# Three whole-table heads instead of two, and VectorE folds the gathered rows before TensorE adds them

### Which function is being tuned?

```python
def _pk(x, Wq_pk, pk_keys):
    q = (x @ Wq_pk).reshape(b, n, P, HEADS, DIM_KEY).transpose(2, 0, 1, 3, 4)
    sim = jnp.einsum('pbnhd,pkhd->pbnhk', q, pk_keys)      # 64 keys a side
    scores, idx = jax.lax.top_k(sim, 16)
    score = (scores[0][..., :, None] + scores[1][..., None, :]).reshape(b, n, HEADS, 256)
    ...
    final_scores, pk_idx = jax.lax.top_k(score, 16)
    final_indices = jnp.take_along_axis(index, pk_idx, axis=-1)
    return (jax.nn.softmax(final_scores, axis=-1), final_indices)
kv_scores, indices = _pk(x, Wq_pk, pk_keys)
ind = indices + offsets[None, None, :, None]
k = jnp.einsum('bnhk,bnhkd->bnhd', kv_scores, keys_table[ind])
v = jnp.einsum('bnhk,bnhkd->bnhd', kv_scores, values_table[ind])
sim = jnp.where(causal, jnp.einsum('bihd,bjhd->bhij', q, k), neg)
out = jnp.einsum('bhij,bjhd->bhid', jax.nn.softmax(sim, axis=-1), v)
```

### Which lines change?

`DENSE` goes from 2 to 3, so batches 1 to 7 gather 5 heads and do 3 over the whole table; an odd number of gathered heads makes one pair of `kT` half gathered and half dense. In batches 1 to 7 VectorE adds rows 8 to 15 of a unit to rows 0 to 7 after the weighting, and TensorE adds 8 instead of 16. The steps of the next batch's dense heads are spread anew, with a preparing part of its own, 4 units long. `FARHEADS`, the number of heads in one look-up, goes from 3 to 2, and four small tiles share room with others.

```diff
-FARHEADS = 3
-DENSE = 2
+FARHEADS = 2
+DENSE = 3
...
-DENSE_AT = 6
-DENSE_REST = DENSE_STEPS * DENSE_AT // UNITS
+PREP_UNITS = 4
+DENSE_AT = [None, 7] + [5] * (B - 2)
+DENSE_REST = [None, 56, 38] + [33] * (B - 3)
...
+ROUTES_PREP = NORM_STEPS + ROUTE_STEPS // 2
+FOLD_AT = 0.7
...
-        look = sb("look", [P, FARHEADS * NEAR * NCAND])
+        look = sb("look", [P, ROWS * NKEY])
-        o_now = sb("o_now", [P, HEADS * D])
-        oT = sb("oT", [P, 4, P])
+        o_now, oT = prob[:, 0, :], probT[:, 0, :, :]
-        comb = sb("comb", [P, 2, TPB, EXP])
-        ymix = sb("ymix", [P, TPB, D])
+        comb = NM["sq"][:, 0, :].rearrange("p (i j e) -> p i j e", i=2, j=TPB)
+        ymix = NM["xc"]
...
-                    if u > 0 and u % 2 == 0:
-                        of = (b, j, hd // 2 - 1) if hd > 0 else (b, j - 1, n // 2 - 1)
+                    if u > 0 and hd % 2 == 0:
+                        of = (b, j, hd // 2 - 1) if hd > 0 else (b, j - 1, pairs(b) - 1)
                         chores.append((TURN_AT, lambda: turn_kT(*of)))
+                    chores.append((FOLD_AT, lambda: fold(b, j, hd)))
                     chores.append((1.0, lambda: add_up(b, j, hd)))
...
-            at = 22
+            at = 20
...
+            def dense_lines(b):
+                at, n = DENSE_AT[b], DENSE_STEPS - DENSE_REST[b + 1] - DENSE_PREP
+                return ((dense(b, DENSE_STEPS - DENSE_REST[b], DENSE_STEPS), evenly(DENSE_REST[b], at) + [0] * (UNITS - at)),
+                        (dense(b + 1, 0, DENSE_STEPS - DENSE_REST[b + 1]),
+                         [0] * at + evenly(DENSE_PREP, PREP_UNITS) + evenly(n, UNITS - at - PREP_UNITS)))
...
             def add_up(b, j, hd):
                 m = unit(b, j, hd)
-                pe.wait_ge(weighed, m + 1)
+                if opening(b):
+                    pe.wait_ge(weighed, m + 1)
+                else:
+                    pe.wait_ge(folded, m - UNITS0 + 1)
                 pe.wait_ge(*bank0_free[0])
-                for k in range(TOPK):
+                n = TOPK if opening(b) else TOPK // 2
+                for k in range(n):
                     last = mm(bank[0][:, 0:2 * D], idf[:], rows[:, slot_of(b, j, hd), k, :],
-                              start=(k == 0), stop=(k == TOPK - 1))
+                              start=(k == 0), stop=(k == n - 1))
...
+            def fold(b, j, hd):
+                if opening(b):
+                    return
+                slot, n = slot_of(b, j, hd), TOPK // 2
+                dve.wait_ge(weighed, unit(b, j, hd) + 1)
+                tt(rows[:, slot, 0:n, :], rows[:, slot, 0:n, :], rows[:, slot, n:TOPK, :], ALU.add).then_inc(folded, 1)
```

More of the change, by code:

```diff
@@ L158, in program @@
         fposf = bestf[:, 0:HEADS, :]
-        look = sb("look", [P, FARHEADS * NEAR * NCAND])
-        assert FARHEADS * NEAR * NCAND >= max(ROWS * NKEY, GATHER * NEAR * NNEAR)
+        look = sb("look", [P, ROWS * NKEY])
+        assert ROWS * NKEY >= max(FARHEADS * NEAR * NCAND, GATHER * NEAR * NNEAR)
         sim2 = look[:, 0:ROWS * NKEY].rearrange("p (r k) -> p r k", r=ROWS)
@@ L283, in program @@
         routed = sem("routed")
-        weighed, w_ready = sem("weighed"), sem("w_ready")
+        weighed, folded, w_ready = sem("weighed"), sem("folded"), sem("w_ready")
         summed, kv_sb, kT_ps, kT_sb = (sem(x) for x in ("summed", "kv_sb", "kT_ps", "kT_sb"))
@@ L336, in slot_of, with pairs, pair_width @@
         def slot_of(b, j, hd):
-            return (j * HEADS + hd if opening(b) else UNITS0 + j * GATHER + hd) % SLOTS
+            return unit(b, j, hd) % SLOTS
         def rows_in(b, j, hd):
-            if opening(b):
-                return 16 * TOPK * ((j * HEADS + hd) // SLOTS + 1)
-            return (b - 1) * (16 * TOPK * UNITS // SLOTS) + 16 * TOPK * ((UNITS0 + j * GATHER + hd) // SLOTS + 1)
+            return 16 * TOPK * (unit(b, j, hd) // SLOTS + 1)
+        def pairs(b):
+            return (heads(b) + 1) // 2
+        def pair_width(b, c):
+            return D * min(2, heads(b) - 2 * c)
         def pair(b, j, c):
-            return j * 4 + c if opening(b) else (b - 1) * (TPB * GATHER // 2) + (TPB * 4 + j * (GATHER // 2) + c)
+            return j * 4 + c if opening(b) else (b - 1) * TPB * pairs(b) + TPB * 4 + j * pairs(b) + c
         def passes(b, h):
@@ L368, in schedule @@
                      load_wg, store):
-            weigh, add_up, turn_kT = sums
+            weigh, fold, add_up, turn_kT = sums
             def route_tile(t):
@@ L430, in batch @@
                     chores = [(WEIGH_AT[q], lambda q=q: weigh(b, j, hd, q)) for q in range(len(WEIGH_AT))]
-                    if u > 0 and u % 2 == 0:
-                        of = (b, j, hd // 2 - 1) if hd > 0 else (b, j - 1, n // 2 - 1)
+                    if u > 0 and hd % 2 == 0:
+                        of = (b, j, hd // 2 - 1) if hd > 0 else (b, j - 1, pairs(b) - 1)
                         chores.append((TURN_AT, lambda: turn_kT(*of)))
+                    chores.append((FOLD_AT, lambda: fold(b, j, hd)))
                     chores.append((1.0, lambda: add_up(b, j, hd)))
                     weave(lines, u, chores)
-                turn_kT(b, TPB - 1, n // 2 - 1)
+                turn_kT(b, TPB - 1, pairs(b) - 1)
             def many(*stages):
@@ L467, in schedule @@
             n_first = 2 * NORM_STEPS + (2 * TPB - 1) * ROUTE_STEPS
-            at = 22
+            n_routes = (TPB - 1) * ROUTE_STEPS + NORM_STEPS
+            at = 20
             batch(0, (first_tower(), paced(weights, UNITS0)),
@@ L471, in schedule @@
                   (many(route_norm(2), *(route_tile(t) for t in range(2 * TPB, 3 * TPB - 1))),
-                   [0] * at + evenly(NORM_STEPS + (TPB - 1) * ROUTE_STEPS, UNITS0 - at)),
-                  (dense(1, 0, DENSE_STEPS - DENSE_REST), [0] * at + evenly(DENSE_STEPS - DENSE_REST, UNITS0 - at)))
+                   [0] * at + evenly(ROUTES_PREP, PREP_UNITS) + evenly(n_routes - ROUTES_PREP, UNITS0 - at - PREP_UNITS)),
+                  (dense(1, 0, DENSE_STEPS - DENSE_REST[1]),
+                   [0] * at + evenly(DENSE_PREP, PREP_UNITS)
+                   + evenly(DENSE_STEPS - DENSE_REST[1] - DENSE_PREP, UNITS0 - at - PREP_UNITS)))
             load_wg(0)
@@ L478, in schedule @@
                        (OUT_STEPS, 20), turn(1), (EXPERTS_STEPS, 30), turn(2)]
-            rest = evenly(DENSE_REST, DENSE_AT) + [0] * (UNITS - DENSE_AT)
-            begin = [0] * DENSE_AT + evenly(DENSE_STEPS - DENSE_REST, UNITS - DENSE_AT)
+            def dense_lines(b):
[3 more added lines that the diff above has]
+                         [0] * at + evenly(DENSE_PREP, PREP_UNITS) + evenly(n, UNITS - at - PREP_UNITS)))
             for b in range(1, B - 2):
+                at = DENSE_AT[b]
                 batch(b, (tower(b), paced(weights, UNITS)),
-                      (routing(b), evenly(TPB * ROUTE_STEPS + NORM_STEPS, UNITS)),
-                      (dense(b, DENSE_STEPS - DENSE_REST, DENSE_STEPS), rest),
-                      (dense(b + 1, 0, DENSE_STEPS - DENSE_REST), begin))
+                      (routing(b), evenly(ROUTE_STEPS, at) + evenly(ROUTES_PREP, PREP_UNITS)
+                       + evenly(n_routes - ROUTES_PREP, UNITS - at - PREP_UNITS)),
+                      *dense_lines(b))
                 store(b - 1)
@@ L489, in schedule @@
             batch(b, (tower(b), paced(weights, UNITS)),
-                  (route(B - 1, TPB - 1), evenly(ROUTE_STEPS, DENSE_AT) + [0] * (UNITS - DENSE_AT)),
-                  (dense(b, DENSE_STEPS - DENSE_REST, DENSE_STEPS), rest),
-                  (dense(b + 1, 0, DENSE_STEPS - DENSE_REST), begin))
+                  (route(B - 1, TPB - 1), evenly(ROUTE_STEPS, DENSE_AT[b]) + [0] * (UNITS - DENSE_AT[b])),
+                  *dense_lines(b))
             store(b - 1)
             last = attend(B - 1, TPB - 1, (ao_h, B * TPB - 1))
-            batch(B - 1, (tower(B - 1), paced(weights[:-1], (TPB - 1) * GATHER) + [5, 5, ATTEND_STEPS - 10] + [0] * 3),
-                  (dense(B - 1, DENSE_STEPS - DENSE_REST, DENSE_STEPS), rest),
-                  (last, [0] * (TPB - 1) * GATHER + [0, 0, 0, 2, 2, 0]))
+            batch(B - 1, (tower(B - 1), paced(weights[:-1], (TPB - 1) * GATHER) + [5, 5, ATTEND_STEPS - 10] + [0] * (GATHER - 3)),
+                  (dense(B - 1, DENSE_STEPS - DENSE_REST[B - 1], DENSE_STEPS),
+                   evenly(DENSE_REST[B - 1], DENSE_AT[B - 1]) + [0] * (UNITS - DENSE_AT[B - 1])),
+                  (last, [0] * (TPB - 1) * GATHER + [0] * (GATHER - 2) + [2, 2]))
             store(B - 2)
@@ L567, in _ @@
                     sp.wait_ge(acc_ps, d * (PER_TAB * per_batch) + PER_TAB * (g + 1))
-                    swap = g * PER_TAB // CHUNKS % 2
+                    swap = (GATHER + g * PER_TAB // CHUNKS) % 2
                     for x in range(2):
@@ L624, in fetch @@
                     ).then_inc(landed[slot], 16)
[L626 to L630, removed]
+            for b in range(B):
```

(39 more changed lines are left out.)

### What does the profiler show before the change?

The page is one execution under the profiler, slowest core; times in us unless marked ns, Lnnn a source line. Parts: engine busy times, 40 slices in busy tenths (PEclk is TensorE's granted clock), DMA queues, the critical chain, the costliest instruction groups (busy, mean ns, idle before and its releaser), DMA issues.

```text
span 4808.4 us, 63620 instructions
## 1 busy us (share of the span) xinstructions
PE 3793.1 (79%) x18018; PEld 2394.0 (50%) x18229; DVE 2836.4 (59%) x10375; ACT 2397.9 (50%) x6614; POOL 3252.1 (68%) x3222
## 2 busy tenths in 40 slices
PE   4698889996889678976898578966897788856656
PEld 3344455463556445654465345644564455534523
DVE  4466676358754777458754975477745641353165
ACT  1345445573556446654565355644565455644321
POOL 1277675477777777777777777777777777777700
PEclk9899899997889789988999798978988898977776
DMA  1011111121222212221222122221222222211200
GB/s 25 17 52 49 47 50 45 43 75 48 53 59 73 56 51 60 73 61 45 60 71 65 49 56 60 74 55 50 62 72 60 54 62 72 59 49 51 59 1 1
DMA packets 240293, 255.34 MB, mean 53 GB/s; under 512 B 183521, under 2 KB 184193, under 8 KB 239938
## 3 DMA queue, kind: packets, MB, share of 16 engines
q0 software_dynamic: 102400, 209.92, 15.8%
q1 hardware_dynamic: 129090, 31.86, 3.0%
q10 hardware_dynamic: 8448, 9.44, 0.6%
HBM read 249.93 MB, written 1.05 MB: 52 GB/s over the span
## 4 chain that ended last, share of the span: by engine, by line
PE 33%; POOL 24%; DVE 23%; issue 10%; ACT 6%; DVEq 3%; DMA 0%; POOLq 0%; ACTq 0%
POOL rows L621 24%; PE bank L730 7%; DVE mwork L1774 4%; PE bank L697 4%; PE bank L685 4%; PE bank L823 3%; ACT rows L1106 3%; PE bank L813 3%; DVE mwork L1780 2%; DVE mwork L1771 2%; DVE xzg L1728 1%; PE bank L1015 1%; PE bank L865 1%; DVE look L1611 1%; PE bank L955 1%
## 5 line engine op out<-in xcount | busy, mean ns | idle before, releaser
L621 POOL DMA_INDIRECT rows<-in_kv_table,ids_now x3200 | 3231.8, 1010 | 1240.8 <-issue 978.6
L1106 ACT ACTIVATE rows<-rows,w_ring 128x128 f32<-128x128 f32 x3200 | 1005.4, 396 | 211.6 <-DMA rows<-in_kv_table,ids_now 210.0
L730 PEld LDWEIGHTS bank<-rows,idf 128*128 128x128 f32 x6400 | 779.2, 200 | 78.8 <-issue 64.3
L730 PE MATMUL bank<-rows,idf 128*128 128x128 f32 x6400 | 790.2, 284 | 18.0 <-ACT rows L1106 12.2
L823 PE MATMUL bank<-weight,tab 128*128 128x512 f32 x896 | 490.8, 631 | 0.6
L1674 DVE TENSOR_REDUCE negmax<-bank 128x1 f32<-128x128 f32 (+3 forms) x256 | 125.7, 491 | 549.2 <-PE bank L866 545.8
L813 PE MATMUL bank<-part,pick 128*128 128x512 bf16 x1231 | 379.5, 415 | 68.5 <-ACT weight L1164 52.8
L1113 ACT ACTIVATE k_now<-bank 128x64 f32<-128x64 f32 x200 | 44.8, 224 | 748.1 <-PE bank L730 748.1
L1258 ACT ACTIVATE mwork<-dt,negA 128x512 f32<-128x512 f32 x256 | 183.9, 720 | 462.3 <-DVE mwork L1774 386.0
L1164 ACT ACTIVATE weight<-bank 128x512 f32<-128x512 f32 x448 | 265.8, 593 | 237.8 <-PE bank L815 231.1
L955 PE MATMUL bank<-mwork,idf 128*128 128x512 f32 x512 | 315.0, 701 | 58.0 <-DVE mwork L1780 55.3
(11 more groups left out here) (306 smaller groups left out, 6078.8 us busy)
## 6 DMA issues: line engine op xcount, KB each, us to landing
rows<-in_kv_table,ids_now POOLq DMA_INDIRECT x3200
tab<-in_kv_table SPq DMA_DIRECT2D x448, 64.0 KB
mwork<-in_W_gT ACTq DMA_DIRECT2D x8, 1024.0 KB, 5.3
out<-h ACTq DMA_DIRECT2D x8, 128.0 KB, 2.0
xzg<-in_ids_by_feature SPq DMA_DIRECT2D x1, 512.0 KB, 3.6
eW<-in_L_ffn_W SPq DMA_DIRECT2D x2, 256.0 KB
wqpk<-in_L_ffn_Wq_pk SPq DMA_DIRECT2D x2, 128.0 KB
wq<-in_L_ffn_Wq SPq DMA_DIRECT2D x2, 128.0 KB
```

What stands on the lines that cost most here:

```text
L621: pool.indirect_dma_start(rows[:, slot, k, :], None, A["kv_table"], bass.IndirectOffsetOnAxis(ap=ids_now[:, parity, c:c + 1], axis=0),).th ...
L730: last = mm(bank[0][:, 0:2 * D], idf[:], rows[:, slot_of(b, j, hd), k, :], start=(k == 0), stop=(k == TOPK - 1))
L1106: last = ac(rows[:, slot, k, :], rows[:, slot, k, :], ACT.Copy, scale=w_ring[:, t % RING, c:c + 1])
```

### What were the times without the change?

| what | value |
|---|---|
| median of 3 runs | 4812.89 us (4809.48 to 4813.99) |
| profiled execution | 4810.3 us, span 4808.4 us |
| PE busy | 3793.1 us, 79% |
| PEld (weight loads, beside PE) | 2394.0 us, 50% |
| VectorE (DVE) | 2836.4 us, 59% |
| ScalarE (ACT) | 2397.9 us, 50% |
| GpSimd (POOL) | 3252.1 us, 68% |
| granted TensorE clock, mean | 0.866 |
| gathers (L621) | 3200, 3231.8 us busy |
| chain that ended last | PE 33%, POOL 24%, DVE 23%, issue 10%, ACT 6% |

### What was predicted before the run?

Gathers on GpSimd bound the kernel before; after the change PE would, at 455 us a batch, taken as 462. Savings of 270 + 47 + 75 - 12 = 380 us give 4430 us, range 4290 to 4570 us at 8 in 10.

### Faster or slower?

Faster: a run takes 0.69% less time than it did.

| | before | after |
|---|---|---|
| median of 5 runs each | 4810.2 us | 4778.45 us (4767.32 to 4785.91) |
| ratio, 95% interval | 1 | 0.9931 [0.9916, 0.9947] |
| span of the profiled execution | 4808.4 us | 4778.7 us |

The change saved 32 us, a twelfth of the 380 that were forecast, and the time lies far above the range of 4290 to 4570 us.

The account below looks back on a forecast made before the run.

Parts of the forecast that it names:

- The limit before: Where the change acts, GpSimd's gather queue sets the pace: 1.34 us per gather, 516 us per batch of 384.
- How much that limit was worth: One gathered head fewer takes 86 us from each of seven batches, 602 us in all, if GpSimd stays the limit.
- the room on PE: After the change PE needs about 422 us a batch; at the densest stretch's busy share, 185.4 of 200 us, 455 us.
- Batches 1 to 5: Batches 1 to 5 take 462 us each, 54 less each, 270 us of the forecast saving.
- Batch 7: The last batch, with no next head to prepare, saves 75 us.
- Batch 6: Batch 6 goes from 497 us to 450, 47 us of the forecast saving.
- Batch 0: Batch 0 gains five dense steps and gets 12 us longer.
- The strongest way to slower: Fold between weighting and PE's sum, 5 us late in 140 units: 700 us back, about 4900 us; chance of slower 0.05.

### Why was the prediction wrong?

**The limit before was named rightly.** The prediction said that GpSimd's gathers, 1.34 us each, set the batch of 516 us. The trace agrees (0.3 us between nearly all gathers). With the fold alone put into the kernel before, which took 306 us of sums off PE, the time rose by 83 us, as the gathers got 52 us longer and waited 30 us more for free slots; GpSimd's share of the chain that ended last rose from 24% to 35%.

**How much that limit was worth was not.** The prediction let fewer gathers bring up to 602 us. With half of the gathers left out of batches 1 to 7 of the kernel before, it took 4624 us, 188 us less and no more, with ScalarE waiting for rows 20 us in all. Some 15 us of this fell to each of batches 1 to 5, and 109 us to batches 6 and 7 together. Its batches 1 to 5 still took 498 to 507 us, with neither a limit by gathers nor a third whole-table head, where 462 were forecast with one. A number close to the 188 stood in the profile before: ScalarE had waited 210 us for gathered rows over the whole kernel.

**The step that failed is the room on PE.** The prediction worked out 422 us of PE's work and 378 of VectorE's a batch; 422 and 373 were measured in batch 3. It then took 92.7%, PE's share in the 200 us around the end of batch 0, as the share that a whole batch can reach, and so 455 us, 462 with a margin. In that stretch VectorE was busy 107 of 200 us. In the middle of a later batch it is VectorE that is full: 142 of 159 us, with PE at 91, since Mamba's gates and the one-hots of the dense heads fall there. PE reached 81% of the batch and not 92.7%. The batch stayed at 519 us, 57 over the 462 of the forecast. Batches 1 to 5 were to get 270 us shorter and got 36 us longer: this is 306 of the 348 us by which the forecast missed. That the kernel got faster at all, as was forecast, comes from batches 6 and 7.

**The main cause** is this: a batch is a row of stretches with different full engines, and every engine takes its work in the same fixed order, so an engine's idle time in one stretch takes none of its work of another. In the kernel after PE is full for 190 of 518 us and VectorE for 159. With 22 us of VectorE's work a batch left out of its full stretch (the second multiplication of the one-hots and two of the four long reciprocals), that stretch shrank from 159 to 136 us while the others kept their lengths, and the kernel took 149 us less. With the folds left out instead, which is as much of VectorE's work (160 us of busy time against 154) but spread over the batches, it took only 50 us less. With 42 us of PE's work a batch left out of the dense chunks (two of the three matmuls that add up key parts), 295 us in all, it took 153 us less. Neither engine is the limit of the whole.

**The sum as measured.** From 4812 us: without the limit by gathers, 188 less (4624); with the third whole-table head and its schedule and 16 rows summed, 245 more (4869); with 8 rows summed and no fold, 140 less (4729); with the fold, 50 more (4778). Fewer gathers and halved sums gave 328 us, and the third head and the fold took 295 back. ScalarE waited for rows less than 40 us in each of the last four of these kernels, so none of their differences is a limit by gathers. The split goes by this order of steps: put first, into the kernel before, the fold with the halved sums cost 83 us, where it gave 91 after the third head.

**The smaller terms.** Batch 7, with no next head to prepare, was to save 75 us and saved 69. Batch 6 was to save 47 and saved 20. Batch 0 was to lose 12 us and lost 21, and batch 1, taken at 54 less, got 32 longer: it runs 56 dense steps in its first seven units, and from 1026 to 1185 us PE is busy 150 of 159 us at the full clock. The strongest way to slower, a fold that comes late in VectorE's order by 5 us in each unit, was real but small: PE waited for it 63 us in 8 of 140 units, and it cost 50 us, not 700.

**Left open.** No other order of the steps was tried, so how much of the time in the middle is the order and how much the work stays unknown; nor was the third head's 245 us split between its PE work and its one-hots. Nor does a run hold apart, where the fold alone cost 83 us, the longer gathers from the later slots; the 52 and 30 us are read from the traces.

### What carries over to other kernels?

Before work is moved off the busiest queue, find how long its consumer waited for it: here that wait, 210 us, was close to the 188 us that were to be had, and the 602 us of gathers that the change took off the queue were not. Then cut the period into stretches by which engine is full, and price each added instruction in the stretch where it lands; an average of 81% on PE can hide 159 us in which VectorE is full. And a helper instruction that shortens one engine's work must be looked at beside the queue that feeds it, which it may slow.

### What did the runs show of the hardware?

A gather gets longer beside VectorE's sums of two SBUF operands. In the kernel after, the 624 gathers that ran beside no work of VectorE took 0.944 us on average, and the 109 that started while a fold ran took 1.47 us. One such place in its timeline:

```profile
2101.57 0.94 POOL L641 DMA_INDIRECT rows<-in_kv_table,ids_now  x1 [0.30 <-issue]
...
2102.14 1.23 DVE L1511 TENSOR_TENSOR rows<-rows 128x1024 f32<-128x1024 f32 x1
...
2102.82 1.36 POOL L641 DMA_INDIRECT rows<-in_kv_table,ids_now  x1 [0.30 <-issue]
```

The gather that started 0.57 us before the fold took 0.94 us; the one that started 0.68 us into it took 1.36. The Trainium skill, "SBUF — State Buffer", section "Who interferes with whom", says that a VectorE instruction with two SBUF inputs contends with a GpSimd instruction that reads SBUF. The trace agrees, if a gather counts as such a reader (its row numbers lie in SBUF), which no run here isolates. The same section of the Trainium skill reports a probe in which `tensor_copy` slowed a DMA and `tensor_tensor` did not; here the gathers took 1.47 us instead of 0.944 beside a `tensor_tensor`, and the measurement decides.

PE's granted clock fell where PE waited for VectorE: 0.74 in the stretch of 159 us, 0.97 and 0.98 in the full ones, so part of that stretch ran at 1.2 GHz. With 22 us of VectorE's work less it was 0.80 there. The Trainium skill, "TensorE: Matmul & The Clock Gate", section "Part 1: The HAM clock gate", gives 1.2 GHz for an idle engine and 2.4 GHz for a warmed one; the trace agrees, with 0.5 and 1.0 as the only granted levels in it. The lower clock seems not to have set the time there, since the stretch shortened by 23 us when VectorE was rid of 22.3; no run changed the clock alone.
